# Layer norm by groups of four tiles, loads over two queues, and idle matmuls around the start of two stacks

**Profiler page.** How to read it: one execution, slowest core, us unless ns; L and a number is a source line. 1 busy time by engine, 2 the same in 40 slices (tenths; PEclk the granted TensorE clock), 3 DMA queues, 4 the chain that set the end, 5 groups by cost and what they waited for, 6 DMA issues and landing times.

```text
span 3206.6 us, 99934 instructions
## 1 busy us (share of the span) xinstructions
PE 3098.6 (97%) x40334; PEld 2145.4 (67%) x40334; DVE 2869.3 (89%) x4973; ACT 2676.4 (83%) x4560; POOL 2404.0 (75%) x1367
## 2 busy tenths in 40 slices
PE   5999999999999999998997899999999999999998
PEld 3676776676777776676564566767667666766766
DVE  6999999999999999996786899999999999999996
ACT  4888888888888888885686788888888888888985
POOL 6878888888888878881003888888888888888883
PEclk8999999999999999999897999999999999999999
DMA  3101001001001000001000000010010010010000
GB/s 88 57 11 32 27 12 31 27 16 27 27 18 25 27 22 8 7 6 53 1 2 36 7 7 6 7 39 6 7 40 6 6 40 6 6 40 6 7 6 16
DMA packets 61598, 65.64 MB, mean 20 GB/s; under 512 B 17622, under 2 KB 54614, under 8 KB 57814
## 3 DMA queue, kind: packets, MB, share of 16 engines
q1 hardware_dynamic: 61142, 59.25, 6.1%
HBM read 37.20 MB, written 9.44 MB: 15 GB/s over the span
## 4 chain that ended last, share of the span: by engine, by line
PE 91%; DVE 4%; ACT 2%; issue 2%; POOL 0%; DMA 0%; SPq 0%; DVEq 0%; ACTq 0%; POOLq 0%
PE ps_a L1302 21%; PE ps_h L1317 19%; PE ps_a L1312 11%; PE ps_t L1295 10%; PE ps_s L1472 8%; PE ps_h L1336 8%; PE ps_h L1446 4%; PE ps_h L1416 1%; PE ps_t L1643 1%; PE ps_h L1654 1%; PE ps_a L1635 1%; DVE arena L643 1%; PE ps_h L1371 1%; PE ps_h L1328 1%; ACT arena L1218 1%
## 5 line engine op out<-in xcount | busy, mean ns | idle before, releaser
L523 POOL TENSOR_TENSOR arena<-arena 128x1024 f32<-128x1024 f32 x384 | 723.1, 1905 | 406.4 <-DVE arena L633 406.4
L507 POOL TENSOR_TENSOR arena<-arena 128x1024 f32<-128x1024 f32 x384 | 768.7, 2002 | 42.9 <-ACT arena L980 29.3
L516 POOL TENSOR_TENSOR arena<-arena 128x1024 f32<-128x1024 f32 x384 | 768.1, 2000 | 30.1
L1302 PE MATMUL ps_a<-w_qk,stream 128*128 128x512 f32 x1536 | 755.6, 615 | 14.6 <-DVE arena L643 12.6
L1317 PE MATMUL ps_h<-arena,w_vo 128*128 128x256 f32 x3008 | 712.6, 380 | 0.2 <-DVE arena L633 0.2
L1317 PEld LDWEIGHTS ps_h<-arena,w_vo 128*128 128x128 f32 x3008 | 548.6, 190 | 99.1 <-issue 40.0
L643 DVE TENSOR_TENSOR arena<-ps_a,arena 128x1024 f32<-128x1024 f32 x384 | 468.0, 1219 | 103.3 <-ACT arena L980 96.5
L980 ACT ACTIVATE arena<-ps_a 128x512 f32<-128x512 f32 x768 | 417.1, 595 | 121.2 <-PE ps_a L1302 119.2
L649 DVE TENSOR_REDUCE arena<-arena 128x16 f32<-128x1024 f32 x384 | 455.6, 1207 | 9.9 <-ACT arena L986 6.8
L1302 PEld LDWEIGHTS ps_a<-w_qk,stream 128*128 128x128 f32 x1536 | 272.1, 192 | 237.5 <-issue 191.2
L986 ACT ACTIVATE arena<-arena 128x1024 f32<-128x1024 f32 x384 | 402.7, 1084 | 8.2
(11 more groups left out here) (218 smaller groups left out, 5116.3 us busy)
## 6 DMA issues: line engine op xcount, KB each, us to landing
w_qk<-fWqkv SPq DMA_DIRECT2D x12, 1024.0 KB, 5.3
arena<-arena SPq DMA_DIRECT2D x192, 48.0 KB, 1.9
vo_scr<-w_vo SPq DMA_DIRECT2D x6, 1024.0 KB, 4.2
w_vo<-vo_scr SPq DMA_DIRECT2D x6, 1024.0 KB, 7.3
arena<-fWqkv SPq DMA_DIRECT2D x6, 512.0 KB
arena<-fWo SPq DMA_DIRECT2D x6, 512.0 KB
arena<-arena SPq DMA_DIRECT2D x192, 16.0 KB, 1.8
w<-fW SPq DMA_DIRECT2D x12, 192.0 KB, 5.8
```

Of the source, the lines that this page charges most:

```text
L507: pool.tensor_tensor(swapped.rearrange("p (c d) -> p c d", d=DH), raw[n].rearrange("p (c d) -> p c d", d=DH), tab.unsqueeze(1).to_broadcas ...
L516: pool.tensor_tensor(r, r, swapped, ALU.add).then_inc(add_s, 1)
L523: pool.tensor_tensor(r, r, rn[u % 2][:, n * HEADS:(n + 1) * HEADS].unsqueeze(2) .to_broadcast([P, HEADS, DH]), ALU.mult).then_inc(rot_s, 1)
L1302: last = pe.matmul(A[:, n * 512:(n + 1) * 512], stream[:, c0:c0 + P], w_qk[:, u // TILES % 2, off:off + 512], start=True, stop=True)
```

**Starting point.**

| what | value |
|---|---|
| time, median of 3 runs | 3207.23 us (3203.8 to 3210.02) |
| the profiled execution | 3208.36 us, span 3206.6 us |
| PE busy | 3098.6 us (97%) |
| DVE, ACT, POOL busy | 2869.3, 2676.4, 2404.0 us |
| chain that ended last | PE 91%, DVE 4%, ACT 2%, issue 2% |
| PE granted clock, mean | 0.987 of full |
| first projection of stack 1, of stack 2 | at 20.18 us, at 1735.62 us |

**Reference program.**

```python
x = x + 0.5 * stack(layernorm(x))      # first stack
x = x + attn(layernorm(x), ...)        # global attention, 4 heads
x = x + 0.5 * stack(layernorm(x))      # second stack

def stack(x):                          # DEPTH = 6 layers
    for i in range(DEPTH):
        x = attn_layer(shift_tokens(x), Wqkv[i], q_scale[i], k_scale[i], Wo[i]) + x
        x = ffn_layer(shift_tokens(x), ln_g[i], ln_b[i], W1[i], b1[i], W2[i], b2[i]) + x
    return x
# attn_layer: q, k, v projections (16 heads of 64), l2 norm of q and k, rotary tables, windows of 32 rows
# ffn_layer: layer norm, W1, a * gelu(gate), W2
```

**Patch.** The first layer norm is split into parts of 4, 4 and 8 tiles, each waiting for its own load of `x`. The first group alone is transposed and copied before step 0; the other groups are normalised, transposed and copied inside steps 0 and 1. The query half of the first weights is loaded apart from the key half, the rotary table of tile 0 apart from that of tiles 1 to 3, and six small loads of gains are issued from ACT's queue instead of SP's. Ahead of the second stack the first group is transposed before the last update of the global attention, and the last group is normalised within step 0. The buffers of the normalised tiles are moved. Idle matmuls are added: 14 before the first transposes, 4 before the second stack, and 8, 6 and 10 in the first two steps of both stacks.

```diff
-LN_PARTS = ((0, 0, 16), (1, 0, 8), ...
+LN_PARTS = ((0, 0, 4), (0, 4, 8), (0, 8, 16), (1, 0, 8), ...
@@ SP
-            for t0 in range(0, TILES, 4): ... then_inc(x_in, 16)
+            load_x(0)
             sp.dma_start(ident[:], c_ident).then_inc(id_in, 16)
-            sp.dma_start(w_qk[:, 0, :], fWqkv[0][:, 0:2 * INNER]).then_inc(w0_in, 16)
-            sp.dma_start(rope[:, 0:4, :], c_rope[:, 0:4, :]).then_inc(gain_in, 16)
-            load_gain(0, 1, gain_in)
+            sp.dma_start(w_qk[:, 0, 0:INNER], fWqkv[0][:, 0:INNER]).then_inc(w0_in, 16)
+            sp.dma_start(rope[:, 0:1, :], c_rope[:, 0:1, :]).then_inc(gain_in, 16)
+            load_x(1)
+            sp.dma_start(w_qk[:, 0, INNER:2 * INNER], fWqkv[0][:, INNER:2 * INNER]).then_inc(wk_in, 16)
+            load_x(2)
+            load_x(3)
+            sp.dma_start(rope[:, 1:4, :], c_rope[:, 1:4, :]).then_inc(rope_in, 16)
@@ POOL
             layer_norm_rstd(0)
+            layer_norm_rstd(1)
             pool.wait_ge(gain_in, 16 * GAIN_DMAS)
-            for u in range(2):
-                make_table(Step(0, 0), u)
+            make_table(Step(0, 0), 0)
+            layer_norm_rstd(2)
+            pool.wait_ge(rope_in, 16)
+            make_table(Step(0, 0), 1)
             steps(0, body)
...
-            pool.wait_ge(g_upd, TILES)
+            pool.wait_ge(g_smx, 2 * g_chunks[-1][-1][0] + 2)
             zero_blocks()
             for u in range(2):
                 make_table(Step(0, 1), u)
+            layer_norm_rstd(9)
@@ DVE, in a step
+                if u == 1:
+                    for g in range(1, 4):
+                        start(st.block, g)
...
                 if even:
-                    if st.on(0):
+                    if u == 0:
+                        layer_norm((2, 9)[st.block])
+                    elif st.on(0):
                         sums(u, 0, sq_q, red_q)
                     if st.on(0):
                         first_part(u, 1, raw_k, kt_ps, t1_k)
+                    if u == 0:
+                        sums(u, 0, sq_q, red_q)
@@ DVE, before the first stack
-            dve.wait_ge(x_in, 64)
+            dve.wait_ge(x_in[0], 16)
             layer_norm_stats(0)
-            layer_norm(0)
-            start(0, 0)
             dve.wait_ge(id_in, 16)
             dve.tensor_scalar(center[:], ident[:], -1.0 / D, None, ALU.add).then_inc(center_done, 1)
+            layer_norm(0)
+            dve.wait_ge(x_in[1], 16)
+            layer_norm_stats(1)
+            start(0, 0)
+            layer_norm(1)
+            for g in range(2, 4):
+                dve.wait_ge(x_in[g], 16)
+            layer_norm_stats(2)
             steps(0, body)
@@ DVE, end of the global attention
                 elif n % 2 == 0:
+                    if n == G_UNITS + 2:
+                        start(1, 0)
                     update((n - 4) // 2)
-            layer_norm(7)
-
-            start(2, 1)
             steps(1, body)
@@ ACT, in step 0: group 1 before the softmax, groups 2 and 3 after the squares
+                if u == 0:
+                    start(st.block, 1)
...
+                if u == 0:
+                    start(st.block, 2)
+                    start(st.block, 3)
@@ ACT, before the first stack
+            load_gain(act, 0, 1, gain_in)
             start(0, 0)
@@ PE, in a step
                     project(u, 0, proj_q)
+                    if u == 0:
+                        ln_transposes(2 * st.block, 1)
+                        turn_over(T[0], 8)
+                    elif u == 1:
+                        pe.wait_ge(start_lo, 4 * st.block + 4)
+                        pe.wait_ge(start_hi, 4 * st.block + 4)
+                        turn_over(T[0], 10)
...
+                    if st.block == 0 and u == 0:
+                        pe.wait_ge(wk_in, 16)
                     project(u, 1, proj_k)
...
+                if u == 0:
+                    for g in range(2, 4):
+                        ln_transposes(2 * st.block, g)
+                    turn_over(T[0], 6)
@@ PE, before the stacks
+            pe.wait_ge(spare_done, 1)
+            turn_over(A[:, 0:512], 14)
             pe.wait_ge(id_in, 16)
-            pe.wait_ge(spare_done, 1)
-            for g in range(4):
-                ln_transposes(0, g)
+            ln_transposes(0, 0)
             steps(0, body)
...
+                if n == G_UNITS + 2:
+                    pe.wait_ge(g_pt_sb, g_groups[-1][-1][0] + 1)
+                    pe.wait_ge(g_smx, 2 * g_chunks[-1][-1][0] + 2)
+                    ln_transposes(2, 0)
...
-            pe.wait_ge(g_pt_sb, g_groups[-1][-1][0] + 1)
-            pe.wait_ge(g_smx, 2 * g_chunks[-1][-1][0] + 2)
-            for g in range(4):
-                ln_transposes(2, g)
+            turn_over(A[:, 0:512], 4)
             pe.wait_ge(zero_done, 2)
             steps(1, body)
```

More of the change, by code:

```diff
@@ L44 @@
 FOLD_STEP = 9
-LN_PARTS = ((0, 0, 16), (1, 0, 8), (1, 8, 12), (1, 12, 16), (2, 0, 4), (2, 4, 8), (2, 8, 12), (2, 12, 16))
+LN_PARTS = ((0, 0, 4), (0, 4, 8), (0, 8, 16), (1, 0, 8), (1, 8, 12), (1, 12, 16), (2, 0, 4), (2, 4, 8), (2, 8, 12), (2, 12, 16))
 STEPS = UNITS + 2
@@ L187, in build @@
         prob_t = carve(INNER)
+        rows0 = used[0]
         g_t = [carve(HEADS * W2T).rearrange("p (h j t) -> p h j t", h=HEADS, j=2) for _ in range(2)]
@@ L214, in build @@
                      LATE + 2: (xn, xn_t, gelu, hid)}
-        used[0] = stage0
-        ln_scratch = carve(TILES * D)
         used[0] = 0
@@ L256, in ln_tile @@
         def ln_tile(n, t):
[L258 to L261, removed]
+            if n == 0:
+                return arena[:, rows0 + t * D:rows0 + (t + 1) * D]
+            if n == 1:
+                return ln_between[:, t * D:(t + 1) * D]
+            c0 = 3 * 512 + t % 4 * D
+            return g_pt[t // 4][:, c0:c0 + D]
         A = ctx.enter_context(nc.psum_tensor("ps_a", [P, 1024], F32))
@@ L303, in late_roots @@
             return blk * (UNITS + 3) + UNITS + d - LATE + 1
-        (const_in, gain_in, late_in, id_in, x_in, w0_in, w1_in, w_in, g_win, zero_done, misc_done, center_done, out_done) = map(
-            sem, "const_in gain_in late_in id_in x_in w0_in w1_in w_in g_win zero_done misc_done center_done out_done".split())
+        (const_in, gain_in, late_in, id_in, w0_in, wk_in, rope_in, w1_in, w_in, g_win, zero_done, misc_done, center_done, out_done) = map(
+            sem, "const_in gain_in late_in id_in w0_in wk_in rope_in w1_in w_in g_win zero_done misc_done center_done out_done".split())
         shifted = [sem(f"shifted{n}") for n in range(3)]
+        x_in = [sem(f"x_in{n}") for n in range(4)]
         spare_done = sem("spare_done")
@@ L351, in build, with load_gain, load_x @@
         block = ctx.enter_context(nc.Block())
+        def load_gain(eng, l0, l1, landed):
+            gain = qk_gain[:].rearrange("p l (a h d) -> p l a h d", a=4, h=2)
+            for a, src in ((0, fqs), (2, fks)):
+                row = src.rearrange("l (h d) -> l h d", h=2)
+                eng.dma_start(qk_gain[:, l0:l1, a * DH:(a + 1) * DH], src[l0:l1].partition_broadcast(P))\
+                   .then_inc(landed, 16)
+                for h in range(2):
+                    eng.dma_start(gain[:, l0:l1, a + 1, h, :], row[l0:l1, 1 - h, :].partition_broadcast(P))\
+                       .then_inc(landed, 16)
         @block.sync
         def _(sp):
-            for t0 in range(0, TILES, 4):
-                sp.dma_start(x_res[:, t0:t0 + 4, :],
-                             x[0].rearrange("(t p) d -> p t d", p=P)[:, t0:t0 + 4, :]).then_inc(x_in, 16)
+            def load_x(g):
+                sp.dma_start(x_res[:, 4 * g:4 * g + 4, :],
+                             x[0].rearrange("(t p) d -> p t d", p=P)[:, 4 * g:4 * g + 4, :]).then_inc(x_in[g], 16)
             def load_fold(layer):
@@ L376, in load_folded @@
                 sp.dma_start(w_1[:, layer % 2, :], w1_scr[layer]).then_inc(w_in, 16)
[L378 to L386, removed]
-            sp.dma_start(ident[:], c_ident).then_inc(id_in, 16)
-            sp.dma_start(w_qk[:, 0, :], fWqkv[0][:, 0:2 * INNER]).then_inc(w0_in, 16)
-            sp.dma_start(rope[:, 0:4, :], c_rope[:, 0:4, :]).then_inc(gain_in, 16)
-            load_gain(0, 1, gain_in)
+            load_x(0)
+            sp.dma_start(ident[:], c_ident).then_inc(id_in, 16)
+            sp.dma_start(w_qk[:, 0, 0:INNER], fWqkv[0][:, 0:INNER]).then_inc(w0_in, 16)
[5 more added lines that the diff above has]
+            sp.dma_start(rope[:, 1:4, :], c_rope[:, 1:4, :]).then_inc(rope_in, 16)
             for dst, src in ((mask[:], c_mask[:, 0:2, :]), (decay[:], c_decay), (ln_g[:], fg), (ln_b[:], fb)):
@@ L396, in _ @@
             sp.dma_start(rope[:, 4:TILES, :], c_rope[:, 4:TILES, :]).then_inc(late_in, 16)
-            load_gain(1, DEPTH, late_in)
+            load_gain(sp, 1, DEPTH, late_in)
             sp.dma_start(b2_col[:], fb2).then_inc(late_in, 16)
@@ L545, in _ @@
             layer_norm_rstd(0)
+            layer_norm_rstd(1)
```

(48 more changed lines are left out.)

**Effect.** The kernel needs nearly the same time, 0.38% more.

The changed kernel takes 3219.25 us (median of 5 runs, 3216.69 to 3221.03) against 3207.23 us before (5 runs, 3203.8 to 3210.02). The ratio is 1.0038, with a 95% interval of 1.0027 to 1.0048: it is slower, by 12 us, where 3192 us was forecast. The profiled execution took 3217.21 us, its span 3215.4 us, which is 8.8 us more than the span of before.

What follows compares the result with a forecast made beforehand. PE was taken to set the end almost everywhere, except at the two openings; 10 us from the first stack and 5 us from the second take 3207 to 3192 us, expected between 3184 and 3201 us.

Steps and rivals of the forecast that it cites:

- the opening, which was to bring 10 us: Opening of the first stack: earlier first projection 9.5 us, full rate 1.8 us, less 1.5 us given back; net 10 us.
- is bound by PE as before and just moves forward: Everything after the two openings: PE still sets the end, so 3207 less 15 gives 3192 us.
- The first projection was to start near 10.5 us: First stack's opening: first projection starts near 10.5 us instead of 20.2 us, about 9.5 us earlier.
- The term for four tiles: First stack's opening: statistics, roots and normalisation fall to a quarter with four tiles, about 2.7 us in all.
- It was to run at full rate, for 1.8 us: First projection of the first stack: 14 idle matmuls fill the wait, so full rate, worth another 1.8 us.
- The work moved into steps 0 and 1 was to give back 1.5 us: First stack, steps 0 and 1: normalisations, copies and idle matmuls now inside them give back about 1.5 us.
- The second stack was to gain 5 us: Start of the second stack: 2.6 us until the weights bound, plus 2 to 3 us from idle matmuls; net 5 us.
- The bound by the weights: Second stack's first projection, at 1735.6 us: weights issued at 1724.5 us land at 1733.0 us, leaving 2.6 us.
- The 2 to 3 us from idle matmuls: Second stack, steps 0 and 1: idle matmuls bring later projections to full rate sooner, worth 2 to 3 us.
- The other side, 3214 us by idle matmuls and copies delaying the steps: First two steps of each stack: 24 low-clock idle matmuls and copies outweigh the early start; near 3214 us; slower 0.05.

**Why the prediction was wrong.**

The forecast was 3192 us, 15 us faster: 10 us from an earlier start of the first stack, 5 us from the second, and all else moving forward unchanged. Measured were 3219.25 us. The forecast failed most in two places. In the profiled executions the opening, which was to bring 10 us, cost 4.6 us by step 2, which is the largest part of the miss; and a stall that nobody had counted cost 6.3 us more in step 5. At the second stack about 1 us came of the 5 us. (The steps are counted by the start of DVE's first product in them, the multiply of the projected queries by the rotary table.)

**The main cause of the slowdown: PE waits for its own code, in a step that the change does not touch.** The prediction said that everything after the openings "is bound by PE as before and just moves forward". In step 5 of the first stack PE stands 4.8 us amid 128 score matmuls, at places where its program has no wait for another engine, while a burst of stores and weight loads from SP fills the DMA engines; the projection behind it takes 3.3 us instead of 2.0 us, at a granted clock of 0.59. From step 5 to step 6 the kernel loses 6.3 us. With that burst spread over three steps, and PE's program untouched, the loss from step 5 to step 6 is 0.2 us and the time is 3209.9 us instead of 3219.25 us. With 38 idle matmuls put into the unused first microseconds of the kernel before, and nothing else of the change, the stall appears in it, 6.0 us from step 5 to step 6, and it takes 3213.79 us against 3207.1 us. The added matmuls moved PE's code by 76 instructions up to there, and the second, longer gap stands behind the same 1986 PE instructions of the trace in both kernels. The packet that carries the code for this place starts 3.9 us behind the first score matmul in the changed kernel and 0.8 us ahead of it with the burst spread, and in both PE goes on some 1.4 us after that packet ends. The trace has no row for the wait itself, and what the first gap (1.7 us) waited for is not shown, only that it goes with the same burst. The Trainium skill, "Runtime: NRT & Kernel Launch", section "Instruction fetch mechanics", says that a sequencer fetches its code in blocks of 16 KiB (256 instructions) over its own DMA queue, mostly hidden; the packets of the code queue here have that size (324 packets, 5.31 MB), but in step 5 the fetch was not hidden.

**The first projection was to start near 10.5 us; it started at 16.8 us.** The term for four tiles was right: statistics, roots and normalisation of the first group took 0.9, 1.0 and 1.1 us, about the 2.7 us forecast, and were done by 9.4 us. What failed is the wait behind it. The loads of gains, issued from ACT, run beside `x`: over the first 8 us the DMA engines moved 115 GB/s, against 216 GB/s with those loads behind `x` on SP, and the second load of `x` landed at 14.6 us instead of by 7.7 us. And DVE takes the statistics of that load ahead of the copy that the projection needs. With the gains back on SP the projection started at 9.9 us and the opening was 5.5 us earlier by step 2. The kernel took 3213.4 us, but its interval (1.0013 to 1.0032 of the time before) overlaps that of the changed kernel. Even then DVE's first product came only at 16.7 us, because the table that it multiplies by waits for the gains, which land at 15.8 us: an early projection could not bring it further forward, and the forecast had no term for that. The Trainium skill, "DMA: Bandwidth & Descriptors", section "Issuing engines are not separate DMA queues", says that transfers from several issuing engines run on the same 16 DMA engines and interleave; the trace agrees, as packets of both queues stand in the same 8 us (823 of SP's and 506 of ACT's). But the engines were busy for only 0.36 of that time, against 0.72 with the gains on SP, so the small loads did not slow the others by filling the engines; by what they did is open.

**It was to run at full rate, for 1.8 us.** It took 3.75 us: the idle matmuls ended at 5.8 us and the projection came only at 16.8 us, with the granted clock at 0.50 from 12 us on. With the gains back on SP, where it started at 9.9 us, it took 1.96 us, which fits the forecast: the wait had become longer than the idle matmuls could bridge. But no run left these 14 out, and in the kernel before with 38 idle matmuls that ended at 5.2 us the projection took 1.9 us even at 20.1 us, behind 11 us in which PE stood and 4 us of transposes. So how the idle matmuls work here is not shown.

**The work moved into steps 0 and 1 was to give back 1.5 us; it gives back about 8 us.** With the burst spread, the gains loaded from SP and the idle matmuls taken out of the steps, DVE's first product came 8.2 us earlier than before and that of step 2 only 0.1 us earlier. The mis-sized terms are the eight normalisations, which by the row of before (16 in 4.67 us) are 2.3 us but took 7.9 us, and the copies in step 1, which were not counted as a wait: PE stands 2.8 us for them before it may reuse their banks. Of the 8 us 4.2 went in step 0, beside the normalisations, and 3.2 in step 1, around that wait. Putting the normalisations ahead of the first product won nothing: the second product then waited for its projection, which took 3.8 us at a granted clock of 0.50, and the kernel took 3207.57 us. A normalisation takes 0.34 us with POOL idle and up to 2.15 us beside POOL's products of 2.0 us. The Trainium skill, "SBUF — State Buffer", section "SBUF: two separate sides", says that VectorE and GpSimd share a pair of ports under an exclusive lock, which some kinds of VectorE operation and any GpSimd operation take for a whole instruction; these lengths agree with it, and that the normalisation is of such a kind is inferred from them.

**The second stack was to gain 5 us.** The bound by the weights was right: they land 7.5 us after the issue of the last load and the projection starts within 0.1 us of that, 3.6 us sooner after the issue than before. Of these, 2.6 us were forecast; the other 1.0 us is luck, since the load itself took 7.5 us instead of 8.5 us. The 2 to 3 us from idle matmuls did not come: in step 1 of the second stack PE stood 3.5 us for copies that were moved there, ten idle matmuls then took 4.0 us, and by step 4 about 1 us is left of the gain. With the idle matmuls taken out of the steps of both stacks the time was 3214.3 us, but its interval overlaps that of the changed kernel, so what they cost in all is open.

**The other side, 3214 us by idle matmuls and copies delaying the steps,** named a part of the opening's loss (the copies) and missed the gains beside `x` and the stall. With the three edits together (burst spread, gains on SP, idle matmuls out of the steps) the kernel takes 3205.33 us against 3205.83 us before (0.999 to 1.0009): these account for the whole loss, and what is left of the change is worth nothing that can be measured. Each against the kernel before in its own measurement, the three savings taken singly add up to 19.7 us and together make 12.5 us; two of the three are not clear of the noise, so their shares are not known to the microsecond.

**What to carry to other kernels.**

Adding instructions anywhere moves all code behind them: where a long program issues bursts of transfers, look for gaps within runs of like matmuls that no engine explains, and spread the burst rather than hunt for a dependency. Small broadcast loads can hold up the loads beside them by far more than their bytes or their share of the DMA engines say; here they belonged behind the loads that the first step waits for, not beside them on another queue. Before work is moved into "idle" time of an engine, price it with what its neighbour does at that moment, and check which banks and buffers it now holds longer.

**What was not expected of the hardware.**

- The same 128 matmuls took 1.5 us or, with their code 76 instructions further on and the DMA engines full, some 7 us. The gaps stood at the same two instructions in the changed kernel (1.7 and 3.1 us) and in the one with the gains loaded from SP (1.25 and 3.8 us). The DMA engines were as full in the kernel before (1.05 from 104 to 108 us), without a gap.
- Six loads of 128 KB in all, on a second queue, brought the rate of the first 8 us from 216 to 115 GB/s, while the share of the DMA engines fell too, from 0.72 to 0.36.
- A DVE normalisation of 0.34 us lasted 2.15 us beside a POOL product of 2.0 us and 2.87 us beside a POOL memset of 2.87 us, while DVE's sums (1.2 us each) did not get longer beside POOL's products.
